# Search for an expert's smallest kept weight: seven candidates and three bits a round in place of three candidates and two bits

## What was changed

A round tries seven candidates in place of three and sets three bits in place of two. Twelve rounds in three pairs of tiles replace sixteen rounds in four pairs. The compare reads and writes 896 values per partition in place of 384, the sum over tiles gives 56 counts in place of 24, and the six pieces after the search start at the fourth pair in place of the fifth.

```diff
-        ROUNDS, CANDS = 4, 3
-        SEARCH = 4
-        assert SEARCH * ROUNDS * 2 >= 31 and SEARCH + 2 <= PAIRS
+        ROUNDS, CANDS = 4, 7
+        SEARCH = 3
+        assert SEARCH * ROUNDS * 3 >= 31 and SEARCH + 2 <= PAIRS
...
                     k.step(dve.scalar_tensor_tensor(out=pass_[:], in0=psC[:], scalar=float(CAP), in1=bits[:],
                                                     op0=ALU.is_ge, op1=ALU.mult))
-                    dve.tensor_scalar(bits[:], bits[:], 2, None, ALU.logical_shift_right)
+                    dve.tensor_scalar(bits[:], bits[:], 3, None, ALU.logical_shift_right)
...
                 for n in range(CANDS):
-                    ins = dve.memset(bits[:, n, :], (n + 1) << 29)
+                    ins = dve.memset(bits[:, n, :], (n + 1) << 28)
```

## What the kernel has to compute

```python
topk_w, topk_idx = jax.lax.top_k(probs, K)                  # K = 2 of E = 8 experts
topk_w = topk_w / jnp.clip(topk_w.sum(-1, keepdims=True), 1e-12)
...
wmat = jnp.where(assigned, pair_w[None, :], -jnp.inf)       # experts x pairs
kept_w, kept_pair = jax.lax.top_k(wmat, cap)                # cap = 640
...
xe = xf[kept_tok]
h = gelu(einsum('ecd,ehd->ech', xe, fc1_w) + fc1_b)
oe = einsum('ech,edh->ecd', h, fc2_w) + fc2_b
y = zeros((N, C)).at[kept_tok].add(oe * kept_w)
sh = gelu(xf @ sh1_w.T + sh1_b) @ sh2_w.T + sh2_b           # shared network, 1024 wide
return sh + y
```

## Where the time went without the edit

| what | value |
|---|---|
| time, median of 3 runs (lowest to highest) | 1285.05 us (1284.93 to 1290.64) |
| profiled execution: its own time, its span | 1293.25 us, 1291.5 us |
| mean granted TensorE clock | 0.878 |
| busy share of the span: PE, PEld, DVE, ACT, POOL | 80%, 73%, 65%, 45%, 25% |
| `shared_gelu` in the span, first matmul to last keep | 948.1 to 1060.7 us |

### Profiler output for the unedited kernel

The page is one execution under the profiler, slowest core; times in us unless marked ns, Lnnn a source line. Parts: engine busy times, 40 slices in busy tenths (PEclk is TensorE's granted clock), DMA queues, the critical chain, the costliest instruction groups (busy, mean ns, idle before and its releaser), DMA issues. The chain is left out here.

```text
span 1291.5 us, 23672 instructions
## 1 busy us (share of the span) xinstructions
PE 1028.0 (80%) x8162; PEld 940.6 (73%) x8162; DVE 840.3 (65%) x2073; ACT 575.2 (45%) x1369; POOL 317.9 (25%) x354
## 2 busy tenths in 40 slices
PE   3799999775889458999999999994669953878760
PEld 2677877564769447999999999994569942878760
DVE  5666677673578676777777767663679603676834
ACT  2445555342579415555555555552144512333310
POOL 4223342125240611010010010000200146242445
PEclk8898999857899668999999999998579975998995
DMA  7152222001142520000000000002300027232235
GB/s 228 51 153 68 58 68 73 3 1 65 37 160 84 132 68 1 1 1 2 1 1 1 1 2 2 1 1 67 125 1 1 18 80 225 92 130 95 72 98 138
DMA packets 71577, 77.76 MB, mean 60 GB/s; under 512 B 16816, under 2 KB 61104, under 8 KB 71088
## 3 DMA queue, kind: packets, MB, share of 16 engines
q1 hardware_dynamic: 65744, 63.52, 16.0%
q0 software_dynamic: 4608, 12.59, 3.2%
q10 hardware_dynamic: 1120, 0.27, 0.1%
HBM read 46.20 MB, written 25.95 MB: 56 GB/s over the span
## 5 line engine op out<-in xcount | busy, mean ns | idle before, releaser
L309 POOL TENSOR_SCALAR t_neg<-t_raw,t_nthr 128x256 bf16<-128x256 f32 (+1 forms) x54 | 60.7, 1139 | 131.0 <-DVE t_nthr L493 131.0
L1586 POOL TENSOR_TENSOR a_toklo<-a_kv,a_tokhi 128x512 fp32r<-128x512 f32 x16 | 22.1, 1381 | 240.9 <-ACT a_tokhi L1532 240.9
L1497 PE MATMUL a_psY<-a_nwhi,a_uhi 128*128 128x256 f32 x256 | 73.4, 287 | 5.0 <-DVE a_ulo L1642 5.0
L453 DVE TENSOR_REDUCE a_nmax<-a_psS 128x4 f32<-128x512 f32 x64 | 41.1, 684 | 53.8 <-PE a_psS L581 53.7
L2223 PE MATMUL x_psY<-x_w2hi,x_ghi 128*128 128x256 f32 x160 | 53.2, 332 | 28.7 <-DVE x_glo L2342 23.0
L1480 PE MATMUL a_psU<-a_pThi,a_tokhi 128*128 128x256 f32 x256 | 72.2, 282 | 0.0
L1480 PE MATMUL a_psU<-a_pThi,a_toklo 128*128 128x256 f32 x256 | 72.2, 282 | 0.0
L1480 PE MATMUL a_psU<-a_pTlo,a_tokhi 128*128 128x256 f32 x256 | 72.1, 282 | 0.0
L1642 DVE TENSOR_TENSOR a_ulo<-a_psU,a_uhi 128x512 fp32r<-128x512 f32 x64 | 44.1, 690 | 42.6 <-ACT a_uhi L1559 42.6
L1614 DVE SCALAR_TENSOR_TENSOR a_klo<-a_psK,a_bk,a_khi 128x512 fp32r<-128x512 f32 x64 | 47.9, 749 | 36.8 <-ACT a_khi L1537 36.8
L1497 PE MATMUL a_psY<-a_nwlo,a_uhi 128*128 128x256 f32 x256 | 71.8, 280 | 0.0
(11 more groups left out here) (390 smaller groups left out, 3879.5 us busy)
## 6 DMA issues: line engine op xcount, KB each, us to landing
t_raw<-in_L_ffn_expert_w SPq DMA_DIRECT2D x16, 512.0 KB, 3.6
x_raw<-in_fc_T SPq DMA_DIRECT2D x16, 512.0 KB, 4.8
m_sorted<-m_zeros SPq DMA_DIRECT2D x1, 5120.0 KB, 16.6
x_xin<-m_sorted SPq DMA_DIRECT2D x8, 640.0 KB, 6.3
m_expert_out<-x_y SPq DMA_DIRECT2D x40, 128.0 KB
a_qkm<-a_qk SPq DMA_DIRECT2D x128, 32.0 KB, 2.0
m_sorted<-m_zeros SPq DMA_DIRECT2D x1, 3072.0 KB, 12.1
e_xin<-m_sorted SPq DMA_DIRECT2D x24, 128.0 KB, 2.1
```

Of the source, the lines that this page charges most:

```text
L309: ins = pool.tensor_scalar(neg[:, own], raw[h % NRAW][:, own], nthr[h % 2][:, n:n + 1], None, ALU.is_lt)
L453: ins = dve.tensor_reduce(nmax[:, r, :], psS[r % 2][:], AX.X, ALU.max, negate=True)
L1497: ins = pe.matmul(psY[:, b, :], u[ch % 2][x][:, f, hh * P:(hh + 1) * P], nw[y][:, f, 2 * j + hh, :], start=first, stop=last, skip_group_ch ...
```

## Timing with the edit

Slower: a run takes 1.2% more time than it did.

The changed kernel takes 1299.33 us (median of 10 runs, 1294.83 to 1303.47) against 1284.42 us for the kernel before on the same chip: a ratio of 1.0115, with a 95% interval of 1.0093 to 1.0138. It is slower by about 14.9 us (11.9 to 17.7).

What follows compares the result with a forecast made beforehand. The prediction took VectorE alone to bound the longer rounds, with TensorE held to its pace. A search ending 7.4 us later plus 11.1 us for one pair behind it gave 18.5 us, all showing: likeliest 1303 us, range 1292 to 1312.

Steps and rivals of the forecast that it cites:

- second term: Behind the search: one more pair without tallies, 96 matmuls on TensorE, comes after it and adds 11.1 us.
- first term: In the search: rounds grow from about 3.03 to 4.8 us, so the last of twelve bars is raised 7.4 us later.
- what holds TensorE: In the search: TensorE is held to VectorE's 4.8 us round because gelu buffers are freed by one split per round.
- the stall at the stores: At the indirect stores: ScalarE's 13.0 us idle returns about 7 us later; if it didn't, about 1290.5 us.

## Review

### Why the prediction was right, and where its sum was off

**The main cause.** The change makes a round of the search longer by 1.45 us (3.03 to 4.48 us from one raising of the search's bar to the next) in a stretch where VectorE had almost no slack: it was busy for 11.14 of the 12.10 us of four rounds, the rest being short gaps. Four long rounds then take 17.90 us, while TensorE's work for the pair of tiles beside them took 12.10 us before. The search ends 3.9 us later with three pairs done instead of four, and the fourth pair, 11.0 us of matmuls, comes behind it. Together that is 14.9 us. The kernel took 14.9 us more (11.9 to 17.7). Both terms are read without the stall at GpSimd's stores: with the 16 stores that sort the tokens for the first choice left out, first bar to last took 45.4 us before and 49.3 after, and last bar to next block 44.2 and 55.2. That sum and time agree to the tenth is chance: in the two traces with the stores in place the block grew by 11.0 us only.

**Each half of the change by itself.** With seven candidates but still sixteen rounds the kernel took 22.4 us more, close to the 21.8 us that its search was longer. With twelve rounds in three pairs but still three candidates it took 4.8 us more (1.5 to 7.7), though its search was 12.2 us shorter. So fewer rounds gain nothing where TensorE is full. They only give back some of the loss from long ones: four rounds of 4.48 us saved, less the pair put behind them, is 17.9 - 11.0 = 6.9 us, and 22.4 - 14.9 = 7.5 us was measured, on two chips.

**Right: the direction and the second term.** The prediction said slower, 1303 us in a range of 1292 to 1312; 1299.33 was measured. Its second term, one pair of 96 matmuls put behind the search at 11.1 us, measured 11.0.

**Wrong in size: the first term.** The search was to end 7.4 us later and ended 3.9 us later. A round became 4.48 us and not 4.8; over eleven rounds that is the 3.5 us by which the sum was too large. The prediction took the compare in proportion to its length, 0.837 us to 1.95, which it called an upper bound and then used as the value. The trace has 1.735 us: 0.898 us for 512 more values, 1.75 ns each, with 0.16 us that doesn't grow. The sum over tiles grew by 0.533 us, as said. One small step, the maximum over candidates, grew by 0.085 us (0.173 to 0.258) and not 0.03. The steps of a round grew by 1.60 us in all, where the prediction had 1.77, and the round itself by 1.45. The other 0.15 us is a term that the prediction put at nothing: neighbouring steps overlap a little more, and the gaps shrank (VectorE idle for 0.96 us of four rounds before, for 0.68 after).

The rate of the compare has a likely reason in its output, which is written with a step of 16 values from one to the next, so that the sum behind it reads in order. The compare took 1.75 ns for a value more, the sum (1086 - 553) / 512 = 1.04 ns. In the Trainium skill, "Vector Engine (DVE) Microarchitecture Reference", section 5.2 (Measured stream behaviour on trn2), an operation whose destination hops 4 KiB at every element takes 1.71 ns per column, where one with everything contiguous takes 1.05. By the same section a destination that steps 24 words at every element takes 2.50 ns or a little more. The trace is near the first two figures; the third it doesn't bear out for its step of 16. No run here wrote the compare in order, so that the step is the reason is a reading and not shown.

**Wrong in mechanism: what holds TensorE.** The prediction named the gelu buffers, freed by one split (VectorE's making of the low part) in each round. The trace shows TensorE waiting at the tally itself: the small matmul that adds the counts over the partitions stands in the middle of TensorE's queue and waits for the count, 11 times and 13.1 us in all, with everything behind it. The pace is the same, since both follow VectorE's round, so the sum didn't suffer.

**Half right: the stall at the stores.** The prediction let the 13.0 us wait of ScalarE return whole, about 7 us later, and saw a time that hardly changes only if it stayed away. That the stores of the first choice cause it is shown: with the stores moved out of the block, or left out, it is gone in both kernels. With them in place it returned, the first store 2.9 us later than before (1026.0 and 1028.9 us), but it returned shorter. Beside the same kernel without the stores, the part behind the search was longer by 12.8 us before and by 9.0 us in the changed kernel. That is why the profiled block grew by 11.0 us and not by 14.9. In ordinary executions the kernels were 20.4 us apart without the stores and 14.9 with them, with intervals that overlap, and the trace of the kernel before is of an execution that took 8.8 us more than its median. So how long the stall usually is, and how much of the loss a shorter one gives back, isn't settled. By what the stores hold ScalarE isn't named by the trace and wasn't tried.

### What to carry to other kernels

Before trading rounds for width, ask which engine is full in the stretch: fewer rounds save nothing when another engine sets the pace, and wider rounds cost nearly all of their length when their own engine has no slack. Count also the work that ran beside the removed rounds; it doesn't vanish, but comes behind the search at the full engine's price. For a longer operation, take the cost per value from two lengths of the same operation where there are two, and call proportion what it is, a bound. And compare the profiled execution's own time with the median before its waits are taken for the usual ones.

### What the runs showed of the hardware that was not expected

Indirect stores by GpSimd held up engines that don't wait for them. In the trace of the kernel before, the 16 stores of the first choice came with one idle stretch of 13.0 us on ScalarE and made the rest of the block 12.8 us longer. In the traces of the other kernels that kept them in place (the changed one, and those with only longer or only fewer rounds) the same stores cost it between 4.2 and 9.0 us. In the changed kernel TensorE's gaps without a named wait sum to 5.6 us beside the stores and are gone without them. Moving the stores behind the block was no way out: the kernel before took 12.2 us more with it.
